# A Mamba mixer and a spectral layer in one kernel: skip term moved into the sums, pieces re-placed among the scans, matrices prepared during the sweep, filters joined to the forward transform

### What is the reference?

```python
def mamba(x, ...):                      # twice: channels in order, and regrouped
    xi, z = split(x @ W_in.T)           # 256 inner channels each
    u = silu(causal_conv4(xi) + conv_b)
    x_dbl = u @ W_x.T                   # dt part, B (16 states), C (16 states)
    dt = softplus(x_dbl[..., :rank] @ W_dt.T + b_dt)
    h = exp(dt * A) * h + (dt * u) * B  # per token, 256 channels x 16 states
    y = sum_n(h * C) + u * D_skip
    return (y * silu(z)) @ W_out.T
# layer 0: x += LN(mamba(x1) + x1*s1 + mamba(x2) + x2*s2) @ W_p.T + b_p; then 8 experts, top 2
# layer 1: x += sweep(LN(x))            # 4 passes of 64 lines: new = line + relu(conv9(carry, w) + b)
# then a spectral layer: filters phi (16) and matrices M_phi_plus, M_phi_minus (4 branches)
s = sigma ** 0.25
out = einsum('btkd,k,kde->bte', U_plus, s, Mpp) + einsum('btkd,k,kde->bte', U_minus, s, Mpm)
# U_plus, U_minus: FFT convolutions of u with phi; branches weighed by softmax(log_weights + gumbel)
```

### What does the change do?

In the mixer, u D is added in `y_bank` by two matmuls with a diagonal matrix (`skip_u`), and VectorE then multiplies the gate straight out of PSUM into `y` (`end_gate`); before, VectorE did u D + sum and GpSimd the gate. C is stored to DRAM and read back spread over 32 rows per state, by transfers that ScalarE issues; before, four matmuls and four ScalarE copies spread it. One of GpSimd's two operations on dt moves to VectorE (`make_dt`). Most front-end pieces stand at another n. The four transfers per block that spread dt become one. Outside the mixer, the matrices stage is gone: the same combination is made in four blocks, one ahead of each pass of the sweep, stored to DRAM and read into `m_stack` during the forward transform. The filters stage and the forward stage become one stage, with 4 PSUM banks for the transform in place of 8.

```diff
+CONV_AT = {25: (0, (0, 1)), 27: (0, (2, 3)), 29: (1, (0, 1)), 31: (1, (2, 3))}
...
-                    for part in range(PARTS):
-                        sp.dma_start(dt_rep[32 * part:32 * (part + 1), k],
-                                     dt_dram[32 * k:32 * (k + 1)]).then_inc(dt_loaded[k], 16)
+                    src = dt_dram[32 * k:32 * (k + 1)].unsqueeze(0).to_broadcast([PARTS, 32, NT])
+                    sp.dma_start(dt_rep[:, k], src).then_inc(dt_loaded[k], 16)
...
-            def front_dt(V):
+            def front_dt(V, half):
                 pe.wait_ge(front_step, STEPS * V + 6)
-                for half in range(2):
-                    nc.tensor.matmul(front[:, half], w["dt"][:, half * C:(half + 1) * C], x_dbl[:],
-                                     start=True, stop=True).then_inc(fronted, 1)
+                nc.tensor.matmul(front[:, half], w["dt"][:, half * C:(half + 1) * C], x_dbl[:],
+                                 start=True, stop=True).then_inc(fronted, 1)
...
+            def skip_u(U, q, half):
+                if half == 0:
+                    pe.wait_ge(gated, U + 1)
+                nc.tensor.matmul(y_bank[:, half], w["d"][:, half], u[:, q % 2, half], start=True, stop=False,
+                                 skip_group_check=True).then_inc(skipped, 1)
+
             def add_up(U, b):
                 j, half = b // 2, b % 2
                 pe.wait_ge(weighed, GROUPS * U + (GROUPS + PARTS * b + PARTS))
-                if j == 0:
-                    pe.wait_ge(y_ready, U + 2)
...
+                pe.wait_ge(dt_ready, V + 1)
...
-                        if n == 1:
-                            spread_c(U, 3)
+                        if n == 0:
+                            add_up(4 * i + (q - 1), 7)
                         if n == 3:
-                            add_up(4 * i + (q - 1), 7)
-                        if n == 5:
                             front_z(V, vq, 0)
+                        if n in (4, 7):
+                            skip_u(U, q, (4, 7).index(n))
+                        if n == 4:
+                            front_z(V, vq, 1)
                         if n == 8:
-                            front_z(V, vq, 1)
-                        if n == 9:
                             front_x(V, vq)
-                        if n == 10:
+                        if n == 17:
                             turn_b(V)
-                            front_dt(V)
+                        if n in (10, 12):
+                            front_dt(V, (10, 12).index(n))
                         if n % 4 == 3 and n >= 7:
                             add_up(U, n // 4 - 1)
-                        if n == 17:
+                        if n == 19:
                             out_proj(U, V)
-                        if n == 15:
-                            spread_c(V, 0)
-                        if n == 19:
-                            spread_c(V, 1)
-                        if n in (21, 22):
-                            turn_dtu(V, n - 21)
-                        if n == 24:
+                        if n in (22, 23):
+                            turn_dtu(V, (22, 23).index(n))
+                        if n == 20:
                             front_order(wi, 4 * i + (q + 2), wq)
-                        if n in (25, 26):
-                            front_conv(4 * i + (q + 2), wq, 0, range(2 * (n - 25), 2 * (n - 25) + 2))
-                        if n == 26:
-                            spread_c(V, 2)
-                        if n in (28, 29):
-                            front_conv(4 * i + (q + 2), wq, 1, range(2 * (n - 28), 2 * (n - 28) + 2))
+                        if n in CONV_AT:
+                            half, tap = CONV_AT[n]
+                            front_conv(4 * i + (q + 2), wq, half, tap)
...
             def act_silu(V, q, first=False):
                 if not first:
-                    act.wait_ge(y_ready, V + 1)
-                    act.wait_ge(gated, V)
+                    act.wait_ge(skipped, 2 * V - 1)
                 for k in range(4):
+                    if k == 2 and not first:
+                        act.wait_ge(gated, V)
...
+            def keep_c(V):
+                act.wait_ge(front_step, STEPS * V + 6)
+                nc.scalar.dma_start(c_dram, x_dbl[STATES:2 * STATES]).then_inc(c_stored, 16)
+
+            def spread_c(V, j):
+                act.wait_ge(weighed, GROUPS * V + BLOCKS_OF_32 * (j + 1))
+                act.wait_ge(c_stored, 16 * V + 16)
+                src = c_dram[PARTS * j:PARTS * (j + 1)].unsqueeze(1).to_broadcast([PARTS, 32, NT])
+                nc.scalar.dma_start(c_rep[:, j], src).then_inc(c_loaded[j], 16)
+
             def act_ln(V):
                 act.wait_ge(corrected, V + 1)
-                nc.scalar.activation(dtu[:], dtu[:], ACT.Ln).then_inc(front_step, 1)
-
-            def copy_c(V, j):
-                act.wait_ge(misc_made, MISC * V + C_AT[j] + 1)
-                act.wait_ge(weighed, GROUPS * V + BLOCKS_OF_32 * (j + 1))
-                nc.scalar.activation(c_rep[:, j], misc[:], ACT.Copy).then_inc(misc_read, 1)
...
+                        if n in (22, 23):
+                            copy_dtu(V, (22, 23).index(n))
...
-                        if n == 4:
-                            copy_c(U, 3)
-                        if n == 7:
+                        if n == 2:
+                            spread_c(U, 3)
+                        if n in (13, 27, 28):
+                            spread_c(V, (13, 27, 28).index(n))
+                        if n == 5:
                             act_silu(V, vq)
-                        if n == 10:
+                        if n == 9:
                             act_x(V)
-                        if n == 12:
+                            keep_c(V)
+                        if n == 19:
                             act_b(V, vq)
+                        if n == 13:
                             act_dt(V)
-                        if n == 13:
+                        if n == 14:
                             act_exp(V)
                         if n == 16:
                             act_ln(V)
-                            copy_c(V, 0)
-                        if n == 20:
-                            copy_c(V, 1)
-                        if n in (22, 23):
-                            copy_dtu(V, n - 22)
-                        if n == 25:
+                        if n == 21:
                             act_order(4 * i + (q + 2), wq)
...
+            def make_dt(V):
+                dve.wait_ge(less, V + 1)
+                dve.wait_ge(front_step, STEPS * V + 13)
+                nc.vector.tensor_tensor(dt[:], dt[:], front[:], ALU.add).then_inc(dt_ready, 1)
...
-            def end_y(U, q):
-
+            def end_gate(U, q):
                 dve.wait_ge(summed, 8 * U + 3)
                 dve.wait_ge(out_ready, U + 2)
                 for half in range(2):
-                    e = nc.vector.scalar_tensor_tensor(out=y[:, half], in0=u[:, (q - 1) % 2, half],
-                                                       scalar=w["d"][:, half:half + 1], in1=y_bank[:, half],
-                                                       op0=ALU.mult, op1=ALU.add)
-                e.then_inc(y_ready, 1)
+                    e = nc.vector.tensor_tensor(y[:, half], gate[:, (q - 1) % 2, half], y_bank[:, half], ALU.mult)
+                e.then_inc(gated, 1)
...
-                        if n % 8 in (0, 3):
+                        if n % 8 in (1, 3):
                             if n < 24:
-                                make_prod(U, q, n // 8 + 1, ON_DVE[n % 8 // 3])
+                                make_prod(U, q, n // 8 + 1, ON_DVE[(1, 3).index(n % 8)])
                             else:
-                                make_prod(V, vq, 0, ON_DVE[n % 8 // 3])
-                        if n == 5:
-                            end_y(U, q)
-                        if n == 15:
+                                make_prod(V, vq, 0, ON_DVE[(1, 3).index(n % 8)])
+                        if n == 2:
+                            end_gate(U, q)
+                        if n == 17:
                             correct(V)
-                        if n == 20:
-                            end_skip(i, U, q)
+                        if n == 19:
+                            make_dt(V)
                         if n == 19:
                             make_dtu(V, vq)
-                        if n == 23:
+                        if n == 19:
+                            end_skip(i, U, q)
+                        if n == 17:
                             history(wi, 4 * i + (q + 2), wq)
...
-            def steps_dt(V):
-                pool.wait_ge(front_step, STEPS * V + 13)
-                nc.gpsimd.tensor_tensor(soft_pos[:], soft_pos[:], dtu[:], ALU.add).then_inc(dt_part, 1)
-                pool.wait_ge(dt_part, V + 1)
-                nc.gpsimd.tensor_tensor(dt[:], soft_pos[:], dt[:], ALU.subtract).then_inc(dt_ready, 1)
```

(156 more changed lines are left out.)

316 lines of the change are left out of this document (123 added, 193 removed).

### What does the profiler show before the change?

The page is one execution under the profiler, slowest core; times in us unless marked ns, Lnnn a source line. Parts: engine busy times, 40 slices in busy tenths (PEclk is TensorE's granted clock), DMA queues, the critical chain, the costliest instruction groups (busy, mean ns, idle before and its releaser), DMA issues. The chain is left out here.

```text
span 8297.3 us, 162622 instructions
## 1 busy us (share of the span) xinstructions
PE 6667.1 (80%) x54862; PEld 4312.6 (52%) x54862; DVE 5439.8 (66%) x6202; ACT 4521.9 (54%) x7719; POOL 3952.9 (48%) x4328
## 2 busy tenths in 40 slices
PE   5777777777777777777777689899998568999996
PEld 2333333333333333333333344699996327888883
DVE  4888888888888888888888568411113246666664
ACT  3777777777777777777777411233333134444441
POOL 1888888888888888888888400000000000000000
PEclk8888888888888888888888899999999789999998
DMA  1111111111111111111111100000000342222226
GB/s 62 39 39 39 39 39 39 39 39 39 39 39 39 39 39 38 37 37 38 38 37 38 64 5 0 12 0 0 0 0 0 125 162 59 65 65 61 63 63 188
DMA packets 295487, 374.16 MB, mean 45 GB/s; under 512 B 60592, under 2 KB 190000, under 8 KB 290864
## 3 DMA queue, kind: packets, MB, share of 16 engines
q1 hardware_dynamic: 294992, 368.56, 15.0%
HBM read 256.18 MB, written 112.20 MB: 44 GB/s over the span
## 5 line engine op out<-in xcount | busy, mean ns | idle before, releaser
L698 DVE TENSOR_TENSOR_SCAN mamba_h<-mamba_decay,mamba_carry,mamba_inject 128x512 f32<-128x512 f32 x2048 | 2511.4, 1263 | 669.7 <-PE mamba_inject L421 436.6
L799 POOL TENSOR_TENSOR mamba_h<-mamba_h,mamba_c_rep 128x512 f32<-128x512 f32 x2048 | 2658.9, 1298 | 160.4
L421 PE MATMUL mamba_inject<-sb_ident,mamba_prod 128*128 128x128 f32 x8200 | 1424.7, 306 | 827.6 <-DVE mamba_h L698 755.2
L421 PEld LDWEIGHTS mamba_inject<-sb_ident,mamba_prod 128*128 128x128 f32 x8200 | 1039.9, 155 | 1881.9 <-DVE mamba_h L698 1227.1
L595 ACT ACTIVATE mamba_decay<-mamba_dt_rep,sb_a_log 128x512 f32<-128x512 f32 x2052 | 1438.1, 713 | 765.2 <-DVE mamba_h L698 763.7
L1159 PE MATMUL sweep_bank<-sweep_run,sb_sweep 128*128 128x128 f32 x9000 | 1007.9, 274 | 16.5 <-DVE sweep_run L1176 16.5
L1159 PEld LDWEIGHTS sweep_bank<-sweep_run,sb_sweep 128*128 128x128 f32 x9000 | 1007.1, 191 | 17.3 <-DVE sweep_run L1176 17.3
L792 POOL TENSOR_TENSOR mamba_carry<-mamba_h,mamba_zero 128x1 f32<-128x1 f32 x2048 | 818.1, 399 | 386.4 <-DVE mamba_h L698 384.9
L587 ACT ACTIVATE mamba_prod<-mamba_dtu_t,mamba_b_t 128x256 f32<-128x256 f32 x2056 | 966.6, 494 | 0.0
L689 DVE TENSOR_TENSOR mamba_prod<-mamba_dtu_t,mamba_b_t 128x1024 f32<-128x1024 f32 x514 | 948.3, 1845 | 3.7 <-ACT mamba_dtu_t L577 3.7
L1822 DVE COPY spectral_g<-spectral_g_bank 128x1024 f32<-128x1024 f32 x512 | 626.4, 1224 | 346.9 <-PE spectral_g_bank L1803 336.0
(11 more groups left out here) (255 smaller groups left out, 7372.8 us busy)
## 6 DMA issues: line engine op xcount, KB each, us to landing
mamba_dt_rep<-dt_kept SPq DMA_DIRECT2D x2080, 64.0 KB, 1.9
dt_kept<-mamba_dt SPq DMA_DIRECT2D x65, 512.0 KB, 2.8
y_within<-spectral_y SPq DMA_DIRECT2D x264, 64.0 KB, 1.9
spectral_y_t<-y_within SPq DMA_DIRECT2D x66, 256.0 KB, 3.8
yhat<-spectral_z SPq DMA_DIRECT2D x33, 512.0 KB, 2.8
uhat<-forward_out SPq DMA_DIRECT2D x8, 2048.0 KB, 7.7
spectral_a<-uhat SPq DMA_DIRECT2D x32, 512.0 KB, 4.5
inverse_rows<-yhat SPq DMA_DIRECT2D x8, 2048.0 KB, 10.9
```

Source lines behind the costliest of these rows:

```text
L421: mm = nc.tensor.transpose(inject[:, n % 3, C * t:C * (t + 1)], prod[:, j % 2, t, k].rearrange("p n c -> p (n c)"), consts["ident"][:])
L698: nc.vector.tensor_tensor_scan(h[:, PARTS * (b % 3) + k], decay[:, n % DECAYS], inject[:, n % 3], carry[:, v, n:n + 1], ALU.mult, ALU.add) ...
L799: nc.gpsimd.tensor_tensor(h[:, at], h[:, at], c_rep[:, j], ALU.mult).then_inc(weighed, 1)
```

### How long did it take before?

| | |
|---|---|
| time, median of 3 (lowest to highest) | 8301.86 us (8300.84 to 8304.58) |
| profiled execution's own time | 8299.05 us |
| its span | 8297.3 us |
| TensorE busy | 6667.1 us, 80% |
| VectorE busy | 5439.8 us, 66% |
| ScalarE busy | 4521.9 us, 54% |
| GpSimd busy | 3952.9 us, 48% |

### Faster or slower?

The edit saved 4.6% of the run time.

The changed kernel takes 7920.76 us in the median (7917.96 to 7936.76), against 8302.33 us for the kernel before in the same rounds: a ratio of 0.9544, with a 95% interval of 0.9528 to 0.9561. The profiled execution has a span of 7916.9 us, 380 us less than before.

What follows compares the result with a forecast made beforehand. VectorE was taken to bound the mixer; 5.5 us net per unit, 64 times, gave 352 us, and outside the mixer 90 us: 8302 - 352 - 90 = 7860 us, between 7720 and 8040 eight times in ten.

Steps and rivals of the forecast that it cites:

- Bound: Mixer: VectorE bounds its 64 units of 74.5 us, busy with scans and products but idle in three kinds of wait.
- Injects, 5 of 7.1 us back: Mixer: of VectorE's 7.1 us wait for injects per unit, about 5 us come back through the earlier front end.
- the strongest way to lose: Mixer: ScalarE, issuing C's transfers in order, waits and decays come late; 8404 us; slower by over 0.2%: 6%.
- The split of the dt matmuls: Mixer, TensorE: splitting them and moving B's transposes away helps return about 5 of 7.1 us per unit of inject waits.
- dt, 2.3 us back for 1.2 us of VectorE: Mixer: VectorE's 2.3 us wait for dt per unit goes; the new addition costs VectorE 1.2 us.
- Output, 0.6 us: Mixer: the output's sum waits about 0.6 us per unit for a matmul that now follows dt.
- Scan 0: Mixer: VectorE's wait for the sums at a unit's first scan, 3.8 us per unit, should stay.
- Outside the mixer, 90 us: At the seams: net 80 us back, and some 10 for stage ends and loads that disappear.
- The 119 us of the matrices stage: Outside the mixer: the stage goes, with 119 us of VectorE's busy and idle time.
- The mixes: Ahead of the sweep's passes: four mixes of 8 matmuls, at most 0.706 us each, cost 23 us.
- the first load: Ahead of the sweep's passes: a first load, allowed 16 us.
- reading the stack back: It competes with the forward transform, and overlapping the filters pays for it: zero net.

### Why was the prediction right in its direction and range, and where its terms were off?

The time was forecast as 7860 us, between 7720 and 8040, and it is 7921. The largest cause found for the 381 us is that GpSimd's addition to dt no longer stands in front of VectorE's product dt u: in the new mixer, with dt spread by four transfers, putting the addition back on GpSimd costs 285 us. Putting the gate back on GpSimd, ahead of the silu of u, costs 116 us there, most of it as longer products on VectorE (753 to 866 us). The stages outside the mixer give 115 us. Against this, the change made a new loss of 280 us: dt is spread by one broadcast transfer per block, which keeps about four of the 16 DMA engines busy (a share of 0.26); with the four transfers put back alone the kernel took 7641 us. If these effects add up, which was not tested, some 145 us are left for the earlier places of the front end's pieces and the other edits in the mixer.

That the forecast came within 61 us is in part luck. The waits for injects gave 171 us less than forecast, for the loss by dt's transfer was not foreseen, and the wait for the output cost 83 us more. Against this stand products that became 145 us shorter, which nobody forecast, and 22 us more from the stages outside the mixer; smaller terms make up the rest.

**Bound.** The prediction said that VectorE bounds the mixer and that its waits are the place to gain. That held. The units were counted from the page's slices as 74.5 us long; by the trace they are 71.1 us. Between the ends it is 70.0 us, so that 3,000 us hold 42.9 units, not 40.3, and the waits are 6.7, 3.6 and 2.2 us per unit, some 5% less than the 7.1, 3.8 and 2.3 that were used.

**Injects, 5 of 7.1 us back.** The idle before scans 13 and 14 did go completely, 5.42 us per unit. But 4.39 us came back before scans 6 to 11, so the sum of VectorE's waits for injects fell only from 436.6 to 287.5 us, 2.3 us per unit in place of 5. This is the term that failed, and the prediction had looked for the danger in the wrong queue: it named C's transfers, issued by ScalarE, as the strongest way to lose, and priced dt's new transfers at nothing. ScalarE waited 401.4 us in all for dt; with the four transfers back this was 5.1 us, the idle before scan 7 fell from 4.27 to 0.22 us, and the kernel was 280 us faster. C's transfers play a part in it: where both move, the two together reach 98 GB/s, no more than dt alone (95 GB/s). How much they alone cost was not tried.

**The split of the dt matmuls.** The prediction counted it, and the transposes of B moved away, as reasons for the gain. With both put back at n = 10 the kernel took 7922 us: they are worth nothing here. What takes the idle before scan 13 away is, by the traces, x_dbl's earlier arrival: TensorE waited 220.2 us for it before and 0.7 us after. That wait cost twice, for behind it the four passes of the dt matmuls took 3.62 us at a granted clock of 0.50 (968 ns a pass in the mean), and without it 619 ns. The gate is not what held x_dbl back once the pieces stood earlier: with the gate on GpSimd again (and dt in four transfers) the idle before scan 13 stayed at 0.00 us, and 1.66 us per unit came before scan 7. That leaves the earlier places of silu and x_dbl, which were not tried alone.

**dt, 2.3 us back for 1.2 us of VectorE.** The wait went from 149.5 to 2.5 us in all, and the addition costs 78.5 us, both as forecast. Its worth in the new order is larger than that difference, 285 us: with the addition on GpSimd VectorE waited 4.63 us per unit, in place of the 2.24 us before. The addition itself took longer there, 3.30 us in place of 2.37 us in the mean.

**Output, 0.6 us.** It is 1.93 us per unit (125.7 us in all, against 5.1). VectorE's step that takes the output projection's sum (`end_skip`) directly follows the product dt u, and the projection is released only by dt. TensorE stood waiting for dt, and behind the wait its granted clock was 0.50: the two matmuls took 2.05 + 1.91 us on a unit's timeline. In the mean of the trace a pass took 928 and 865 ns, against 594 and 597 ns before the change, which is some 1.2 us more per unit for its four passes; the forecast had no term for this.

**Scan 0.** The wait for the sums at a unit's first scan, which was forecast to stay, did stay: 3.51 us before, 3.49 us after.

**Not forecast: shorter products.** VectorE's products fell from 948.3 to 803.6 us in all. A product takes 1.2 us when nothing holds it up, and up to 2.86 us when a long operation of GpSimd is under way as it starts: with the gate back on GpSimd the product beside it went from 1.23 to 2.48 us in the mean. That fewer long operations on GpSimd and the products' other places account for the 145 us is read from these lengths; the places were not tried alone. It is not GpSimd's work alone: with dt's four transfers, and GpSimd's work unchanged, they took 753 us.

VectorE's account over the whole mixer, in us, adds up to the measured 268.5 (of the scans' 40 us only 10 are shorter scans, 1263 to 1258 ns in the mean; the rest is more overlap of neighbouring records):

```
                          before   after   difference
scans, busy               2511.4  2471.3     -40
products, busy             948.3   803.6    -145
idle for injects           436.6   287.5    -149
idle for the sums          224.6   193.9     -31
idle for dt                149.5     2.5    -147
idle for the output          5.1   125.7    +121
idle for decays              0.0    28.7     +29
addition to dt, busy         0.0    78.5     +79
the rest                                     +15
```

**Outside the mixer, 90 us.** It was 112 us by the traces and 115 by the run that had this part alone. The 119 us of the matrices stage went, as said. The mixes were priced at 23 us and the first load at 16; they took 9.4 and 8.4 us, and the sweep grew by 16.0 us. The forward stage with the filters in it ends with stores and reloads that wait for each other, yet the stretch from the turn to the spectral stage is 125.3 us shorter, so the overlap paid for reading the stack back, as assumed.

### What carries over to other kernels?

Merging four transfers into one broadcast saves issues, but look at the share of busy DMA engines where it runs: a share of 0.26 meant about four engines here, and a transfer off the critical path can still come late enough to hold an engine that everything follows in order. When a front end is interleaved with a bound engine's work, follow the wait back through every in-order engine: with one releaser gone (GpSimd's gate), another held the same chain (dt's transfer, which the same change had slowed), and undoing each edit alone tells which of a bundle's edits pay. Price an operation moved off a slow engine by the wait it would cause in the new order, not by the wait it caused in the old one. And look at TensorE's granted clock behind each of its waits: here a wait of a few us was followed by matmuls at half the clock.

### What did the runs show of the hardware?

Products and GpSimd's operations ran in turn, not side by side. In the kernel before (timeline, same columns as above; L786 and L788 are GpSimd's addition and subtraction, L689 the product):

```profile
1056.02 2.38 POOL L786 TENSOR_TENSOR mamba_soft_pos<-mamba_soft_pos,mamba_dtu 128x1024 f32<-128x1024 f32 x1
...
1056.63 2.86 DVE L689 TENSOR_TENSOR mamba_prod<-mamba_dtu_t,mamba_b_t 128x1024 f32<-128x1024 f32 x1
...
1058.48 3.21 POOL L788 TENSOR_TENSOR mamba_dt<-mamba_soft_pos,mamba_dt 128x1024 f32<-128x1024 f32 x1
```

The product ends at 1059.49 us, 1.09 us after the addition's end at 1058.40, nearly a product's own 1.2 us; the subtraction, which took 2.35 us in the mean of the changed kernel, ends 2.20 us after the product. By the Trainium skill (SBUF — State Buffer, "SBUF: two separate sides") VectorE's instructions with two SBUF inputs and GpSimd's that read SBUF take a shared pair of ports in turn, each for a whole instruction; by that rule, the trace agrees.

Two broadcasts whose outermost dimension is four, issued from two queues, together ran at 98 GB/s, the rate of one alone (95 GB/s); the four transfers of 32 rows before ran at 140 GB/s, with a share of 0.56 of the engines, while SyncE issued them about every 0.4 us.

TensorE's granted clock stood at one of two levels, 1.00 and 0.50 (2.4 and 1.2 GHz), and it was at the lower one behind TensorE's waits. In the kernel before TensorE did nothing from 1037 to 1040 us while it waited for x_dbl, the clock fell in that stretch, and the dt matmuls ran at 0.50 (first line). In the changed kernel the output projection did so behind two waits of 3.17 and 1.49 us (second line):

```profile
1041.00:1044.62 3.62, 3.62 (x6) 1.43 (x6) 0.00 (x0) 2.91 (x7) 2.15 (x3) 0.50 0.00 0
```

```profile
1008.15:1011.90 3.75, 3.75 (x5) 1.58 (x6) 1.22 (x1) 3.75 (x10) 3.59 (x5) 0.50 0.37 140
```

So the change moved the low clock from one piece to others: a pass of the dt matmuls took 968 ns before and 619 ns after in the mean, one of the output projection about 595 ns before and 897 ns after, one of the gate's second matmul 668 and 1069 ns. Over the whole mixer the granted clock was 0.88 before and 0.90 after.
